# Sums of squares spread over eight TensorE tiles and two PSUM banks in a gated attention stack, with a new order of work

**Profiler page.** The page is one execution under the profiler, slowest core; times in us unless marked ns, Lnnn a source line. Parts: engine busy times, 40 slices in busy tenths (PEclk is TensorE's granted clock), DMA queues, the critical chain, the costliest instruction groups (busy, mean ns, idle before and its releaser), DMA issues.

```text
span 2149.4 us, 81160 instructions
## 1 busy us (share of the span) xinstructions
PE 1888.2 (88%) x35624; PEld 963.4 (45%) x35624; DVE 1624.3 (76%) x2479; ACT 1401.2 (65%) x2514; POOL 1113.0 (52%) x317
## 2 busy tenths in 40 slices
PE   1386786788999999999998999999999999999986
PEld 0011121124556555455555555554555555555553
DVE  7365473727889888788887888788888788889873
ACT  0032324176878887688777787777877778778772
POOL 8000000017776575666657576665756566576540
PEclk9567676799999999999999999999999999999997
DMA  3321303000000000000000000000000000000001
GB/s 101 59 39 21 62 4 65 6 15 3 4 3 18 22 8 13 4 18 23 8 12 4 18 19 11 5 12 18 18 13 3 14 18 18 13 3 13 3 3 60
DMA packets 27768, 41.46 MB, mean 19 GB/s; under 512 B 2505, under 2 KB 24392, under 8 KB 26568
## 3 DMA queue, kind: packets, MB, share of 16 engines
q1 hardware_dynamic: 27400, 36.05, 7.1%
HBM read 30.61 MB, written 5.24 MB: 17 GB/s over the span
## 4 chain that ended last, share of the span: by engine, by line
PE 71%; issue 22%; POOL 3%; DVE 2%; ACT 2%; DMA 0%; POOLq 0%; ACTq 0%; DVEq 0%
PE Y L311 44%; PE X L311 27%; POOL big L1342 2%; POOL big L1359 1%; ACT big L852 1%; DVE big L1160 0%; ACT big L782 0%; DVE big L1169 0%; ACT big L837 0%; PE X L773 0%; DVE big L1128 0%; DMA scored_out<-rot_sb 0%; ACT big L885 0%; DVE big L1152 0%; DVE X L1133 0%
## 5 line engine op out<-in xcount | busy, mean ns | idle before, releaser
L1367 POOL TENSOR_TENSOR big<-big,rot_sb 128x2048 f32<-128x2048 f32 x96 | 438.7, 4570 | 550.8 <-ACT big L782 550.8
L311 PE MATMUL X<-big 32*64 32x64 f32 (+5 forms) x24984 | 547.3, 222 | 72.7 <-DMA big<-piece_scratch 34.9
L311 PEld LDWEIGHTS X<-big 32*64 32x64 f32 (+3 forms) x24984 | 397.2, 120 | 348.8 <-issue 222.6
L852 ACT ACTIVATE big<-big,negb,rn 128x64 f32<-128x64 f32 x1536 | 523.8, 431 | 4.2 <-DVE negb L1138 3.9
L1376 POOL TENSOR_TENSOR big<-big 128x2048 f32<-128x2048 f32 x96 | 435.3, 4560 | 0.3 <-DVE big L1169 0.3
L782 ACT ACTIVATE big<-Y 128x1024 f32<-128x1024 f32 (+1 forms) x336 | 298.9, 899 | 193.2 <-PE Y L311 159.7
L311 PE MATMUL Y<-xs,slab 128*128 128x512 f32 x768 | 392.9, 635 | 21.2 <-issue 17.2
L1160 DVE TENSOR_TENSOR big<-Y,rot_sb 128x1024 f32<-128x1024 f32 x192 | 234.1, 1219 | 38.4 <-ACT big L782 38.2
L1169 DVE STREAM_SHUFFLE big<-big 128x2048 f32<-128x2048 f32 x96 | 248.6, 2589 | 0.0
L1359 POOL TENSOR_TENSOR big<-big 128x512 f32<-128x512 f32 x16 | 20.3, 1268 | 404.6 <-DVE big L1100 404.6
L311 PE MATMUL Y<-slab,xs 128*32 128x128 f32 x6144 | 201.5, 275 | 29.8 <-issue 21.5
(11 more groups left out here) (108 smaller groups left out, 1898.2 us busy)
## 6 DMA issues: line engine op xcount, KB each, us to landing
slab<-qkv SPq DMA_DIRECT2D x12, 768.0 KB, 4.4
big<-piece_scratch SPq DMA_DIRECT2D x36, 128.0 KB
big<-piece_scratch SPq DMA_DIRECT2D x12, 384.0 KB
piece_scratch<-rot_sb SPq DMA_DIRECT2D x8, 384.0 KB, 2.5
w_sb<-w SPq DMA_DIRECT2D x6, 341.0 KB
wo_sb<-wo SPq DMA_DIRECT2D x12, 128.0 KB, 2.1
wo_sb<-wo SPq DMA_DIRECT2D x24, 64.0 KB, 2.3
big<-x SPq DMA_DIRECT2D x4, 256.0 KB, 3.8
```

The source lines that it names most:

```text
L311: return pe.matmul(o, l, r, start=start, stop=stop, **k)
L852: n = act.activation(seg, seg, ACT.Exp, bias=negb[:, p, w:w + 1], scale=rn[:, par, p, w:w + 1])
L1367: pool.tensor_tensor((uq, uk)[t].rearrange("p (b t) -> p b t", b=B), (qE, kE)[t].rearrange("p (b t) -> p b t", b=B), rot_sb[:, 2 * t + 1:2 ...
```

**Starting point.**

- median of 3 runs: 2146.12 us (2144.62 to 2149.19)
- the profiled execution: 2151.19 us, span of the trace 2149.4 us
- PE busy: 1888.2 us, 88% of the span
- DVE busy: 1624.3 us, 76%
- ACT busy: 1401.2 us, 65%
- POOL busy: 1113.0 us, 52%
- chain that ended last: PE 71%, issue 22%, POOL 3%, DVE 2%, ACT 2%, DMA 0%

**Computes.**

```python
for i in range(6):
    x = attn_layer(shift_tokens(x), Wqkv[i], q_scale[i], k_scale[i], Wo[i]) + x
    x = ffn_layer(shift_tokens(x), ln_g[i], ln_b[i], W1[i], b1[i], W2[i], b2[i]) + x

def attn_layer(x, Wqkv, qs, ksc, Wo):         # 16 heads of 64, windows of 32 tokens
    q, k, v = split(x @ Wqkv)                 # 128 -> 3 * 1024
    q = l2norm(q) * qs                        # l2norm: t / max(norm(t), 1e-12), over the 64 of a head
    k = l2norm(k) * ksc
    q = q * cos * scale + rotate_half(q) * sin * scale
    k = k * cos / scale + rotate_half(k) * sin / scale
    sim = q @ [previous window, own window of k].T * 8, masked; attn = softmax(sim)
    return (attn @ v) @ Wo

def ffn_layer(x, g, bln, W1, b1, W2, b2):
    xn = layernorm(x) * g + bln
    a, gate = split(xn @ W1 + b1)
    return a * gelu(gate) @ W2 + b2
```

**Patch.** In `norms` the second chunk's heads trade places: the sums of half `hh` of chunk `p` go to partitions `64 pp + 32 (hh ^ p)` of bank `p` of a two-bank output, in place of four accumulating matmuls into one bank. The sixteen matmuls of an item then name eight different pairs of row half and column quarter, with two accumulating matmuls (q, k) each; before they named four, with four each. The scores of chunk 1 and the values follow the same exchange (`scores`, `value` through `heads_v`), so the output weights load without their exchanged halves, in one transfer for three. The transposition `norms_read` reads both banks (128 x 1024 for 128 x 512), and the small links of the inverse roots work in on-chip memory (the spent `mx0` and `mneg`) in place of a PSUM bank. The order in `quarter` is new on all four engines, with other banks for `norms`, `centre_x` and `variance`, and with the waits that fit these.

The diff below is cut: in the functions `quarter` only the calls are shown, without their `if Q.on(...)` lines and without the bank waits, except those on `rs` and `ss_tr`. `@@` lines name the engine.

```diff
-        sumcols = ((512, 545, 544, 543), (513, 512, 545, 544))
+        sumcols = ((512, 545), (513, 512))
...
-        ss_t = sb("ss_t", [128, NW, 32])
+        ss_t = sb("ss_t", [128, 2, NW, 32])
...
+        ss_q, ss_r = mx0[:].rearrange("p h q -> p (h q)"), mneg[:].rearrange("p q h -> p (q h)")
...
+        def heads_v(par, pp, hh):
+
+            a = slab[:, par, pp, 2, 64 * hh:64 * hh + 64]
+            return bass.AP(a.tensor, a.offset, [list(a.ap[0]), [2 * 3 * 128 + 64 - 128 * hh, 2], [1, 64]])
...
             def out_weights(row, par):
-                sp.dma_start(wo_sb[:, par, 0:2], wo[ds(row, 2)].rearrange("k p c -> p k c")).then_inc(ld_wo[par], 16)
-                for a in (0, 64):
-                    sp.dma_start(wo_sb[a:a + 64, par, 2:4],
-                                 wo[ds(row + 2, 2), 64 - a:128 - a].rearrange("k p c -> p k c")).then_inc(ld_wo[par], 16)
+                sp.dma_start(wo_sb[:, par], wo[ds(row, 4)].rearrange("k p c -> p k c")).then_inc(ld_wo[par], 16)
...
                             n = mm(Y[r:r + 32, 128 * w:128 * w + 128].rearrange("p (k c) -> p k c", k=2),
-                                   xs[:, b, W * w:W * w + W], slab[:, par, pp::2, 2, 64 * hh:64 * hh + 64])
+                                   xs[:, b, W * w:W * w + W], heads_v(par, pp, hh))
...
-            def norms(i):
+            def norms(i, out):
                 for t in range(2):
                     need(pe, sq_ok[t], 2 * i + 2)
                 stand(pe)
                 for t in range(2):
-                    for p in range(2):
-                        for pp in range(2):
-                            for hh in range(2):
-                                r, c = slice(64 * hh, 64 * hh + 64), sumcols[hh][2 * t + p]
-                                o = 1024 * p + 512 * pp
-                                n = mm(bank(Y, 1)[64 * pp + 32 * hh:64 * pp + 32 * hh + 32], const_sb[r, c:c + 32],
-                                       (sqq, sqk)[t][r, o:o + 512], start=t + p == 0, stop=t + p == 2)
+                    for pp in range(2):
+                        for hh in range(2):
+                            for p in range(2):
+                                r, c = slice(64 * hh, 64 * hh + 64), sumcols[hh][t]
+                                z, o = 64 * pp + 32 * (hh ^ p), 1024 * p + 512 * pp
+                                n = mm(out[z:z + 32, 512 * p:512 * p + 512], const_sb[r, c:c + 32],
+                                       (sqq, sqk)[t][r, o:o + 512], start=t == 0, stop=t == 1)
                 n.then_inc(ss_mm, 1)
...
-                            r, q = slice(64 * hh, 64 * hh + 64), 64 * pp + 32 * hh
+                            r, q = slice(64 * hh, 64 * hh + 64), 64 * pp + 32 * (hh ^ p)
                             o = mm(X[q:q + 32, c - n:c], qr[par][r, e - W:e], kr[par][r, e - n:e],
                                    start=False, stop=True, skip_group_check=True)
...
@@ TensorE @@
             def quarter(Q):
-                    need(pe, rs, LINKS * Q.item(0, 0) + LINKS)
-                    query(1, Q.batch(0), 0)
+                    scores(Q.item(0, 0), 0, 0)
+                    key(1, Q.batch(0), 1)
                     masks(1)
-                    key(1, Q.batch(0), 1)
                     scores(Q.item(0, 0), 0, 1)
                     key(1, Q.batch(0), 0)
...
                     hidden(Q.part(-2), 2, bank(Y, 2, 2))
-                    norms(Q.item(0, 1))
                     hidden(Q.part(-2), 1, bank(X, 2, 2))
-                    out_project(Q.item(-1, 1), 1, bank(Y, 0), Q.depth(-1) if Q.batch(-1) == 0 else None)
...
-                    masks(0)
+                    norms(Q.item(0, 1), bank(X, 0, 2))
+                    out_project(Q.item(-1, 1), 1, bank(Y, 0), Q.depth(-1) if Q.batch(-1) == 0 else None)
+                    down(Q.part(-2), bank(X, 3))
                     query(0, Q.batch(1), 1, Q.part(1), Q.depth(1) if Q.batch(1) == 0 else None)
-                    down(Q.part(-2), bank(X, 3))
-                    scores(Q.item(0, 1), 1, 0)
-                        need(pe, rs, LINKS * Q.item(0, 1) + LINKS)
                     query(0, Q.batch(1), 0)
+                    need(pe, ss_tr, Q.item(0, 1) + 1)
+                    masks(0)
+                    scores(Q.item(0, 1), 1, 0)
+                    key(0, Q.batch(1), 1)
...
                     masks(1)
-                    key(0, Q.batch(1), 1)
                     scores(Q.item(0, 1), 1, 1)
...
                     value(0, Q.batch(1), 1)
+                    centre_x(Q.part(-1), Q.batch(-1), bank(Y, 0))
+                    outputs(Q.item(0, 0), 0, 1)
...
-                    centre_x(Q.part(-1), Q.batch(-1), bank(X, 0))
-                    outputs(Q.item(0, 0), 0, 1)
+                    variance(Q.part(-1), bank(X, 0))
                     value(0, Q.batch(1), 0)
                     value(0, Q.batch(1), 2)
-                    variance(Q.part(-1), bank(Y, 3))
-                    norms(Q.item(1, 0))
+                    norms(Q.item(1, 0), bank(Y, 2, 2))
                     out_project(Q.item(0, 0), 0, bank(Y, 0), Q.depth(0) if Q.batch(0) == 0 else None)
...
                     spread(Q.part(-1), bank(X, 2, 2))
+                    need(pe, ss_tr, Q.item(1, 0) + 1)
+                    query(1, Q.batch(1), 1, None, Q.depth(1) if Q.batch(1) == 0 else None)
+                    query(1, Q.batch(1), 0)
                     masks(0)
-                    query(1, Q.batch(1), 1, None, Q.depth(1) if Q.batch(1) == 0 else None)
-                    scores(Q.item(1, 0), 0, 0)
             stack(pe, quarter, -2, 1)
...
-            def norms_read(i):
+            def norms_read(i, src):
                 need(v, ss_mm, i + 1)
-                v.transpose(ss_t[:].rearrange("p w c -> p (w c)"), bank(Y, 1)).then_inc(ss_tr, 1)
+                v.transpose(ss_t[:].rearrange("p h w c -> p (h w c)"), src).then_inc(ss_tr, 1)
 
             def norms(i, par):
                 need(v, ss_tr, i + 1)
                 for p in range(2):
                     need(v, e_ok[p], i - 1)
                 base, steps[0] = LINKS * i, 0
-                a, t, r = Y[:, 512:576], Y[:, 576:640], rn[:, par].rearrange("p c w -> p (c w)")
-                link(v.tensor_scalar(a.rearrange("p (c w) -> p c w", c=4), ss_t[:, :, 0:4].rearrange("p w c -> p c w"),
+                a, t, r = ss_q, ss_r, rn[:, par].rearrange("p c w -> p (c w)")
+                link(v.tensor_scalar(a.rearrange("p (t h w) -> p h w t", t=2, h=2), ss_t[:, :, :, 0:2],
                                      1e-24, 0.125, ALU.max, ALU.mult), rs, base)
                 inverse_root(r, a, t, rs, base)
...
@@ ScalarE @@
             def quarter(Q):
-                    squares(Q.item(0, 0), 1)
-                    centred_square(Q.part(-2), bank(X, 0))
-                    value(Q.item(0, 0), 0, 1)
-                    value(Q.item(0, 0), 0, 0)
-                    outputs(Q.item(-1, 0), 1)
-                    value(Q.item(0, 0), 0, 2)
                         params(Q.depth(-2), Q.part(-2))
-                    centred(Q.part(-2), bank(X, 0), Q.depth(-2))
+                    centred(Q.part(-2), bank(Y, 0), Q.depth(-2))
+                    value(Q.item(0, 0), 0, 1)
+                    outputs(Q.item(-1, 0), 1)
+                    value(Q.item(0, 0), 0, 2)
+                    value(Q.item(0, 0), 0, 0)
                     exps(Q.item(-1, 1), 1, 1, LOW)
                     exps(Q.item(-1, 1), 1, 1, HIGH)
+                    query(Q.item(0, 1), 1)
+                    passed_on(Q.part(-3), Q.batch(-3))
+                    query(Q.item(0, 1), 0)
+                    squares_half(Q.item(0, 1), 0, 1)
+                    squares_half(Q.item(0, 1), 0, 0)
                     normed(Q.part(-2))
-                    query(Q.item(0, 1), 1)
-                    squares_half(Q.item(0, 1), 0, 1)
-                    query(Q.item(0, 1), 0)
-                    passed_on(Q.part(-3), Q.batch(-3))
-                    squares_half(Q.item(0, 1), 0, 0)
                     key(Q.item(0, 1), 1)
                     exps(Q.item(0, 0), 0, 0, LOW)
                     key(Q.item(0, 1), 0)
...
                     exps(Q.item(0, 0), 0, 0, HIGH)
                     squares(Q.item(0, 1), 1)
                     value(Q.item(0, 1), 1, 1)
-                    value(Q.item(0, 1), 1, 0)
                     outputs(Q.item(-1, 1), 1)
                     gelu(Q.part(-2), 0, bank(X, 0, 2))
+                    gelu(Q.part(-2), 2, bank(Y, 2, 2))
+                    gelu(Q.part(-2), 1, bank(X, 2, 2))
                     value(Q.item(0, 1), 1, 2)
                     tables(Q.depth(1), Q.item(0, 1))
-                    gelu(Q.part(-2), 2, bank(Y, 2, 2))
-                    gelu(Q.part(-2), 1, bank(X, 2, 2))
+                    value(Q.item(0, 1), 1, 0)
                     exps(Q.item(0, 0), 0, 1, LOW)
                     exps(Q.item(0, 0), 0, 1, HIGH)
                     query(Q.item(1, 0), 1)
```

(146 more changed lines are left out.)

43 lines of the change are left out of this document (3 added, 40 removed).

**After the run.** The kernel needs nearly the same time, 0.47% more.

The changed kernel takes 2154.47 us (median of 14 runs, 2147.74 to 2161.43) against 2144.86 us for the kernel before, measured again beside it (14 runs, 2136.1 to 2149.84). The ratio is 1.0047, 95% interval 1.0031 to 1.0063: slower by half a per cent, where 2070 us was forecast.

What follows compares the result with a forecast made beforehand. The prediction took TensorE to bound the stack until VectorE or a wait takes over. From 2146 us it took 86 us for the shorter blocks and added 10 us for new waits: 2070 us, range 2050 to 2105.

Steps and rivals of the forecast that it cites:

- the sum: Whole kernel: 2146 us, less 86 for the shorter sums-of-squares blocks, plus 10 for new waits, gives 2070 us.
- TensorE sets the pace: In the stack, TensorE is busy 387 of 400 us, so its removed work shortens the end until VectorE or waits take over.
- The block falls from 3.64 to about 1.85 us: Sums-of-squares block: eight tiles run at a time where four did, saving 1.8 us in each of 48 items, 86 us.
- The transposition of two banks costs 0.5 us more: VectorE's transposition of the sums takes about 1.23 us for 0.717, adding 25 us of VectorE work over 48 items.
- VectorE stays below TensorE, 28.4 us an item: VectorE's share of an item rises from 27.9 to 28.4 us, still below the 31.6 us that TensorE would leave.
- 10 us given back for new waits: New waits in the new order of work, with VectorE tighter, were expected to cost some 10 us.
- The way to the other side: Block stays at 3.6 us without overlap beyond four tiles, new waits add 0.5 us an item: about 2170 us; slower 0.09.

**Why the prediction was wrong.**

The change made the kernel slower by 0.47% (2154.5 us for 2144.9). The forecast was 2070 us, in the range 2050 to 2105, with 0.88 for faster.

**The main cause** is a side edit that the sum priced at nothing: the eleven small VectorE links of the inverse roots moved from PSUM to on-chip memory (SBUF). There, a link that meets a running GpSimd operation waits until that ends. In the changed kernel 40 links took over 0.3 us, 87.0 us in all, where they need about 0.2 us each; every one of them ended 0.05 to 0.09 us after a GpSimd operation did. They stand in front of the addition that frees the bank of the next query, so TensorE waited too. With the links alone put back into PSUM the kernel took 2078.2 us, 76 us less than the changed one and 3.3% less than the kernel before (ratio 0.9668, 0.9641 to 0.9694). With the links left in on-chip memory and GpSimd's operations cut to 128 columns, no link waited and the kernel took 2078.3 us; with both edits 2078.7 us. So it is neither the memory nor GpSimd's work alone, but both at once. That is the step of the prediction that failed: it kept the links at their old length, at no cost, and they cost 76 us.

The Trainium skill has this, in "SBUF — State Buffer", section "SBUF: two separate sides": VectorE's second pair of SBUF ports is shared with GpSimd as an exclusive lock. A VectorE operation in a two-port mode, or with two SBUF inputs against a GpSimd operation that reads SBUF, takes it for the whole instruction, and whichever engine comes second waits. The trace agrees: the blocked links are a tensor-scalar with its one source and its result in SBUF (up to 4.40 us) and a two-input link with both inputs in SBUF (up to 4.50 us), and with the links in PSUM none is blocked (198 to 230 ns in 48 instances of the first link). In which mode the tensor-scalar ran the trace does not tell.

Point by point:

- **TensorE sets the pace, so work taken from it comes off the end.** Half right. With the links in PSUM, doubling the block again to 3.66 us cost 47 us (2078.2 to 2125.3) of the 77 us of TensorE work it added. In the changed kernel the same doubling cost 14 us. There TensorE idles 24 to 26 us of 400, where it idled 13.
- **The block falls from 3.64 to about 1.85 us, because eight tiles run at a time.** Right: 1.95 us at the median, 2.04 us on average, so that 78 us went and not 86. It was read from two other blocks of the kernel, one with four streams and one with two row groups on the same partitions.
- **The transposition of two banks costs 0.5 us more.** Right: 1.25 us for 0.717.
- **VectorE stays below TensorE, 28.4 us an item.** This is where it broke, though the comparison itself held: in two stretches of 400 us VectorE was busy for 357 and 353 us, TensorE for 376 and 374 us.
- **10 us given back for new waits.** Wrong in sign. Without the blocked links the rest of the change gives nothing back: at the same TensorE work in the block it is 21 us faster than the kernel before (2125.3 for 2146.3 us).
- **The sum without the links.** With the links in PSUM the kernel took 2078 us, near the forecast of 2070. That is in part luck: two errors met, 86 us for TensorE's work that was worth 47, and 10 us lost that were 21 us gained.
- **The way to the other side.** It was named as tiles that do not overlap, with 2170 us. The time came near to it, 2154 us, by another way.

The steps from kernel to kernel: 2146 us, less 21 for the order and the rest of the change, less 47 for the shorter block, plus 76 for the links, is 2154 us. They are differences between neighbouring runs, so they must add up; another sequence of the edits would split them otherwise.

Where it hurts most is the fill of the software pipeline. The first six of the 48 items took 204.8 us for 177.0 before, and 176.3 with the links in PSUM. Nine links were held there, 31.5 us in all, and the items took 28.5 us longer than with the links in PSUM: nearly the whole wait arrives. In the 40 items behind, the changed kernel still gained 18.9 us, and with the links in PSUM 58.8 us (1301.0 us for 1359.9). How the 76 us divide between the fill and the rest is read from the starts of the items alone (28.5 us in the first six, 39.9 us in the next 40, between the two traces); no run separates them.

Part of the loss may come by way of TensorE's clock. From the first to the last transposition the granted clock averaged 0.974 in the changed kernel, 0.985 with the links in PSUM, 0.990 before, and 0.998 with the links in PSUM and the block doubled; it is lower where TensorE was busy less (92%, 95%, 96% and 97% of that stretch, in this order; between 500 and 560 us of the changed kernel it was busy for 39 of 60 us at a clock of 0.83; before, for 54 us at 0.97). As an estimate, the missing share of the clock times the length of the stack is 41 us in the changed kernel and 22 us with the links in PSUM. So at most some 19 us of the 76 us came through the clock. In the same way at most some 19 us of the 30 us of TensorE work that the doubled block did not add to the time were paid by a better clock (22 us less 3). One trace of each was read, and no run holds the clock fixed.

The cost of the move hangs on the order of work. The kernel before with its links in on-chip memory took 2152.2 us, ratio 1.0034, and its links waited nearly as much: 56 of them took over 0.3 us, 68.4 us in all (maximum 1977 ns), for 40 and 87.0 us in the changed kernel. Its first six items took 182.7 us for 177.0, and the 40 behind them no longer than before (1353.3 us for 1359.9). So the length of the waits alone does not give their price; what absorbs them in the old order no run shows.

**What to carry to other kernels.**

When a change moves the operands of a small VectorE operation of these kinds (tensor-scalar, or two inputs) from PSUM to on-chip memory, price it at the length of the GpSimd operations that can run beside it, not at its own: here 0.2 us became up to 4.5 us. Then look at what stands behind it: 57 us of such waits cost 6 to 7 us in one order of work, 78 us cost 76 us in another. Keep one operand of such a link in PSUM while GpSimd is at work, if a bank is free: here the bank cost nothing that shows (2078.7 us with it and 2078.3 us without, both with short GpSimd operations). And go through a diff for its side edits: the main edit did shorten its block (by 1.6 us), and a side edit took more than its gain back.

**What the runs showed of the hardware.**

- An operation's length says nothing of its wait. An operation of 64 columns, 0.18 to 0.28 us alone, took up to 4.50 us beside a GpSimd operation of 4.53 us, and GpSimd's operations kept their length (4.50 to 4.64 us in all 192 of 2048 columns).
- Not every VectorE operation between on-chip tiles is held. In the kernel after, the shuffles of 128x2048 never took over 2.64 us (all 96 began beside a GpSimd operation, and 39 ended before it), the row sums of 128x1024 (L1130) never over 1.33 us and the reciprocals of 128x16 never over 0.255 us (47 of 96 began and ended beside a GpSimd operation). The blocked ones were tensor-scalar operations and one with two on-chip inputs. One source alone does not set the free ones apart, since the tensor-scalar has one too:

```profile
1191.40 4.57 POOL L1365 TENSOR_TENSOR big<-big 128x2048 f32<-128x2048 f32 x1 [0.85 <-DVE big L1156]
1192.61 2.58 DVE L1156 STREAM_SHUFFLE big<-big 128x2048 f32<-128x2048 f32 x1
```

- Eight 64x32 float32 tiles, two row halves writing the same partitions of two banks, do sixteen matmuls of 512 columns (32 instructions) in 1.95 us at the median; four tiles in one bank took 3.64 us.
